# Staggered recurrence steps, one block-diagonal product for the layer 1 logits, and gate activations by bank

## What was changed

The slots get a new order, in which the pairs are staggered and one pair ends at a time; the last pair's second and third step follow each other. The parts of the two sides of the layer 1 terms are laid at partitions 0 and 32; VectorE multiplies the second side into a block-diagonal operand by head, once for each graph, and one product over the mask then gives both terms of four heads. The activations of r and z are told of by themselves, ahead of that of hn, and wait for the step before to be done; three pairs of buffers are shared. The leanings of the scheduler are other numbers.

```diff
-SLOTS = [(k + s, i) for k in range(0, PAIRS, NS) for i in range(LAYERS) for s in range(NS)]
+SLOTS = ([(0, 0), (1, 0), (0, 1), (1, 1), (0, 2), (2, 0), (1, 2)]
+         + [t for p in range(2, PAIRS - 1) for t in ((p, 1), (p + 1, 0), (p, 2))] + [(PAIRS - 1, 1), (PAIRS - 1, 2)])
...
-NODE = sorted([("agg", g) for g in range(len(SLOTS))] + [("turn", g) for g in range(len(SLOTS))], key=lambda t: 2 * t[1] + (3 if t[0] == "turn" else 0))
+def node_place(t):
+
+    kind, g = t
+    alone = g + 1 < len(SLOTS) and SLOTS[g + 1][0] == SLOTS[g][0]
+    return 2 * g + (0 if kind == "agg" else 1 if alone else 3)
+
+
+NODE = sorted([(kind, g) for kind in ("agg", "turn") for g in range(len(SLOTS))], key=node_place)
...
-            task("act", ("gates_u", g, c), 1074, of("pe", "gates_u", g, c, GATES - 1), of("dve", "biases"), *last)
-            task("dve", ("gates_u", g, c), 800, of("act", "gates_u", g, c, lag=LAT - 358), *last[:1])
+            task("act", ("gates_rz", g, c), 720, of("pe", "gates_u", g, c, 1), of("dve", "biases"), *last)
+            task("act", ("gates_hn", g, c), 360, of("pe", "gates_u", g, c, GATES - 1), of("act", "gates_rz", g, c, lag=0))
+            task("dve", ("gates_u", g, c), 800, of("act", "gates_hn", g, c), *last[:1])
...
-        tr, tz, hn, pre, nn, dd = ([sb(f"{n}_{c}", [P, TOK]) for c in range(KC)]
-                                   for n in ("tr", "tz", "hn", "pre", "nn", "dd"))
+        tr, tz, hn = ([sb(f"{n}_{c}", [P, TOK]) for c in range(KC)] for n in ("tr", "tz", "hn"))
+        pre, nn, dd = hn, tr, hn
...
+        by_head = per_stream("by_head", lambda n: [P, H, P], BF16)
...
+                settle(pool.memset(rows[s][:], 1.0))
...
-                w = 2 * H if layer == 1 else 2
-                src = terms[s][:, 0:n, :] if layer == 1 else h2[s][:, 0:n, D:L2C]
-                to = parts[s][:, 0:n, 0:3 * w].rearrange("p n (a b) -> p n a b", a=3)
-                left = rest[s][:, 0:n, 0:w]
...
+                if layer == 1:
+                    sides = "p n (s h) -> p n s h"
+                    src = terms[s][:, 0:n, :].rearrange(sides, s=2)
+                    left = rest[s][:, 0:n, :].rearrange(sides, s=2)
+                    to = [parts[s][:, 0:n, 0:2 * SIDE].rearrange(sides, s=2)[:, :, :, H * a:H * (a + 1)] for a in range(3)]
...
-                if gate == GATES - 1:
+                if gate:
                     last.then_inc(gates_filled[c], 1)
...
                     k, half = divmod(u, 2)
+                    pe.wait_ge(spread[s], nth(q, k, graphs=1))
                     row = rows[s][:, k, :]
 
                     pe.matmul(bank[:], ident_b[:], neg1[p][:, g0 + k, :].unsqueeze(1).to_broadcast([P, HU, P]),
                               start=True, stop=False, skip_group_check=True)
-                    pe.matmul(bank[:], row, sel16[:, HU * half:HU * (half + 1), :].rearrange("r a b -> r (a b)"),
-                              start=False, stop=False, skip_group_check=True)
-                    for h in range(HU):
-                        last = pe.matmul(bank[:, h * P:(h + 1) * P], sel16[:, H + HU * half + h, :], row,
-                                         start=False, stop=(h == HU - 1), skip_group_check=True)
-                    return last
+                    return pe.matmul(bank[:], row, by_head[s][:, HU * half:HU * (half + 1), :].rearrange("r a b -> r (a b)"),
+                                     start=False, stop=True, skip_group_check=True)
...
-                act.wait_ge(gates_filled[c], g + 1)
+                act.wait_ge(gates_filled[c], 2 * g + 1)
+                if g:
+
+                    act.wait_ge(h_ready[c], g)
                 act.activation(tr[c][:], bank3(gates_rz[c], 2)[:, 0, :], ACT.Tanh, bias=half_b[:, c:c + 1], scale=0.5)
+                act.activation(tz[c][:], bank3(gates_rz[c], 2)[:, 1, :], ACT.Tanh,
+                               bias=half_b[:, KC + c:KC + c + 1], scale=0.5).then_inc(z_ready[c], 1)
+
+            def gate_hn(g, c):
+                act.wait_ge(gates_filled[c], 2 * (g + 1))
                 act.activation(hn[c][:], bank3(gates_ih[c], 2)[:, 1, :], ACT.Identity,
                                bias=half_bh[:, 2 * KC + c:2 * KC + c + 1], scale=0.5).then_inc(r_hn_ready[c], 1)
...
-                dve.memset(sel16[:], 0.0)
+                for s in range(NSTR):
+                    dve.memset(by_head[s][:], 0.0)
...
-                dve.tensor_copy(sel16[0:6 * H], pick16[:].unsqueeze(2).to_broadcast([6 * H, 2 * H, P]))
+                for s in range(NSTR):
+                    dve.tensor_copy(by_head[s][0:3 * H], pick[0:3 * H, :].unsqueeze(2).to_broadcast([3 * H, H, P]))
...
+            def spread_heads(q, k):
+
+                s = STREAM[q]
+                if k:
+                    dve.wait_ge(att_filled[s], filled(q, at(q, 1, "X", 2 * k - 1)))
+                else:
+                    dve.wait_ge(*drained(q, at(q, 1, "R")))
+                side = slice(SIDE, SIDE + 3 * H)
+                dve.tensor_tensor(by_head[s][2 * SIDE:2 * SIDE + 3 * H], rows[s][side, k, :].unsqueeze(1).to_broadcast([3 * H, H, P]),
+                                  pick[side, :].unsqueeze(2).to_broadcast([3 * H, H, P]), ALU.mult).then_inc(spread[s], 1)
```

More of the change, by code:

```diff
@@ L36 @@
 SLOPE = 0.2
+SIDE = 32
 EPS = 1e-5
@@ L107 @@
 FILL = 0.9
+SPREAD = 640
 SMALL_PRODUCT = 56
@@ L110 @@
 IDENT_READY = 1600
-LEAN = [[1849060, -783638, -6515738], [2535094, -2783905, -5768258], [-313736, 67244, -2168820], [-7035160, -520822, 2302105], [3816452, -6511932, -2603951], [-5834053, 2796377, -2453728], [1243313, 702122, 2404943], [-2659354, 1428812, 2228406], [-427301, -4355595, -3233944]]
-PAIR_LEAN = [-20024, 596435, -2109744, -2212246, -7189736, 2699971, -47706, -6363526]
+LEAN = [[3320515, 2030351, 3867094], [-124112, -2295751, -1973259], [-1937156, 2137773, 3453204], [5904228, 1194662, 2475966], [-1316305, -218720, -2704447], [1625233, 2989972, -6591751], [188459, 1788456, 1156670], [-1045902, 289570, 2260734], [1386755, 3806524, -3515811]]
+PAIR_LEAN = [-1276859, -770106, -1199322, -1254354, -2299639, 373344, -2232406, -24337]
 LOADS = (["wT_0", "wih_0", "wih_1", "wih_2", "xT_0", "vectors", "whh_0", "whh_1", "whh_2", "x_0", "adj_0", "xT_1", "x_1", "adj_1", "wT_1", "wT_2", "bias1"]
@@ L222, in tasks @@
                     if g:
-                        deps += [of("dve", "gates_u", g - 1, c), of("act", "gates_u", g - 1, c)]
+                        deps += [of("dve", "gates_u", g - 1, c), of("act", "gates_rz", g - 1, c)]
                         deps += [of("pe", "gates_h", g - 1, KC - 1, GATES - 1, lag=0)]
@@ L293, in tasks @@
                 deps += [of("dve", "negs", p), att("act", (layer, "R", 0))]
+                if layer == 1:
+                    deps += [of("dve", "spread", q, u // 2)]
             if kind == "Y":
@@ L303, in tasks @@
                 deps += [att("dve", (2, "X", 0), 2)]
-            spent = {"T": cost(0, 218), "P": 748 if layer == 1 else 718, "R": cost(20, 56), "X": 690 if layer == 1 else cost(20, 168),
+            spent = {"T": cost(0, 218), "P": 748 if layer == 1 else 718, "R": cost(20, 56), "X": 450 if layer == 1 else cost(20, 168),
                      "Y": 436 if layer == 1 else cost(0, 109), "O": 660, "A": 218 if layer == 1 else cost(0, 432)}[kind]
@@ L322, in tasks @@
                 drain[b] = me("act")
+                if layer == 1:
+                    for k in range(n):
+                        task("dve", ("spread", q, k), SPREAD, me("act") if not k else of("pe", "att", q, POS[n][1, "X", 2 * k - 1], 0))
             elif kind == "X" and layer == 1:
@@ L385, in leaning @@
         return LEAN[q][CONTENT[ITEMS[q][2]][j][0] - 1]
-    if what in ("norm0", "apply0"):
+    if what in ("norm0", "apply0", "spread"):
         return LEAN[arg[0]][0]
-    if what in ("agg", "gates_h", "gates_u", "gru", "split", "turn"):
+    if what in ("agg", "gates_h", "gates_u", "gates_rz", "gates_hn", "gru", "split", "turn"):
         return PAIR_LEAN[SLOTS[arg[0]][0]]
@@ L483, in graph_layers @@
         ident_b = sb("ident_b", [P, P], BF16)
-        pick16 = sb("pick16", [6 * H, 2 * H])
+        pick = sb("pick", [P, H])
         pick2 = sb("pick2", [6, 2])
-        sel16 = sb("sel16", [P, 2 * H, P], BF16)
         sel2 = sb("sel2", [P, 2, P], BF16)
@@ L579, in graph_layers @@
             sems(n, NSTR) for n in ("att_filled", "xT_hi_ready", "parts_ready", "mtop_ready", "summed", "prob_ready"))
-        exp_ready, less_ready, y0_ready, added, normed, stored = (
-            sems(n, NSTR) for n in ("exp_ready", "less_ready", "y0_ready", "added", "normed", "stored"))
+        exp_ready, less_ready, spread, y0_ready, added, normed, stored = (
+            sems(n, NSTR) for n in ("exp_ready", "less_ready", "spread", "y0_ready", "added", "normed", "stored"))
         att_drained = [sems(f"att_drained_{s}", len(banks[s])) for s in range(NSTR)]
@@ L749, in cut_terms @@
                 pool.wait_ge(*drained(q, at(q, layer, "P", n - 1)))
```

(34 more changed lines are left out.)

## The computation

```python
# layer 0, three steps
m = jnp.einsum('bnd,de->bne', h, weight[i])
aggr = jnp.einsum('bst,bsd->btd', A, m)
r = jax.nn.sigmoid(i_r + h_r)
z = jax.nn.sigmoid(i_z + h_z)
n = jnp.tanh(i_n + r * h_n)
h = (1.0 - z) * n + z * h
...
# layer 1, eight heads
logit = lf[:, :, None, :] + ls[:, None, :, :]
logit = jax.nn.leaky_relu(logit, negative_slope=ALPHA)
logit = jnp.where(G[..., None] == 1, logit, NEG_INF)
attn = jax.nn.softmax(logit, axis=2)
out = jnp.einsum('bijh,bjhc->bihc', attn, h)
```

## The kernel as it stood

| | us |
|---|---|
| timed, median of 3 runs (lowest to highest) | 423.34 (423.21 to 423.46) |
| the profiled execution's own time | 423.63 |
| its span, slowest of 8 cores | 421.8 (419.2 to 421.8) |
| PE busy | 404.5 (96%) |
| weight loads (PEld) | 378.2 (90%) |
| DVE busy | 263.8 (63%) |
| ACT busy | 272.4 (65%) |
| POOL busy | 179.6 (43%) |

### Profiler output for the unedited kernel

The page is one execution under the profiler, slowest core; times in us unless marked ns, Lnnn a source line. Parts: engine busy times, 40 slices in busy tenths (PEclk is TensorE's granted clock), DMA queues, the critical chain, the costliest instruction groups (busy, mean ns, idle before and its releaser), DMA issues.

```text
span 421.8 us, 9836 instructions; the slowest of 8 cores (419.2 to 421.8 us)
## 1 busy us (share of the span) xinstructions
PE 404.5 (96%) x3619; PEld 378.2 (90%) x3637; DVE 263.8 (63%) x676; ACT 272.4 (65%) x792; POOL 179.6 (43%) x425
## 2 busy tenths in 40 slices
PE   7999999999999999999999999999999999999993
PEld 6889999998889999999999899899999997888882
DVE  4676554458457565675655483948556576678864
ACT  2433544346896653664599765557687589998793
POOL 1022324345305753555544152474734333238575
PEclk9999999999999999999999999999999999999997
DMA  7840000022000000220000000000000000000002
GB/s 196 235 132 2 2 1 2 2 62 64 2 2 2 0 2 7 57 64 2 26 27 2 2 2 2 2 2 2 25 27 3 2 0 2 2 2 2 2 2 101
DMA packets 6815, 11.26 MB, mean 27 GB/s; under 512 B 880, under 2 KB 2288, under 8 KB 6768
## 3 DMA queue, kind: packets, MB, share of 16 engines
q1 hardware_dynamic: 6768, 10.63, 8.6%
HBM read 8.53 MB, written 2.10 MB: 25 GB/s over the span
## 4 chain that ended last, share of the span: by engine, by line
PE 69%; POOL 7%; DVE 7%; ACT 6%; DMA 5%; issue 3%; SPq 2%; POOLq 0%; DVEq 0%
PE gates_rz L785 9%; PE gates_rz L786 8%; PE gates_rz L787 8%; PE gates_ih L785 5%; PE gates_ih L787 4%; PE gates_ih L786 4%; PE node_bank L861 3%; PE att_bank L998 3%; DMA bias<-in_proj_b 3%; PE att_bank L1023 2%; PE node_bank L913 2%; PE att_bank L785 2%; PE att_bank L803 2%; PE att_bank L1006 2%; PE att_bank L975 2%
## 5 line engine op out<-in xcount | busy, mean ns | idle before, releaser
L706 POOL TENSOR_TENSOR dd<-h_feat,nn 128x256 f32<-128x256 f32 x48 | 35.9, 754 | 92.0 <-ACT nn L1071 91.9
L785 PE MATMUL gates_rz<-h_hi,whh_hi 128*128 128x256 f32 x192 | 57.9, 302 | 0.8 <-issue 0.8
L785 PE MATMUL gates_rz<-u_hi,wc_hi 128*128 128x256 f32 x192 | 57.0, 297 | 0.1
L1060 ACT ACTIVATE tr<-gates_rz,half_b 128x256 f32<-128x256 f32 x48 | 22.6, 470 | 49.6 <-PE gates_ih L787 49.2
L786 PE MATMUL gates_rz<-h_lo,whh_hi 128*128 128x256 f32 x192 | 53.7, 280 | 0.0
L787 PE MATMUL gates_rz<-h_hi,whh_lo 128*128 128x256 f32 x192 | 53.7, 280 | 0.0
L786 PE MATMUL gates_rz<-u_lo,wc_hi 128*128 128x256 f32 x192 | 53.6, 279 | 0.0
L787 PE MATMUL gates_rz<-u_hi,wc_lo 128*128 128x256 f32 x192 | 53.6, 279 | 0.0
L1100 ACT ACTIVATE prob<-prob,mtop 128x128 f32<-128x128 f32 x128 | 49.8, 399 | 2.0 <-DVE mtop L1309 1.6
L1309 DVE TENSOR_REDUCE mtop<-prob 128x4 f32<-128x512 f32 (+2 forms) x50 | 28.4, 571 | 27.4 <-ACT prob L1095 27.1
L1243 DVE SCALAR_TENSOR_TENSOR pre<-tr,hn 128x256 f32<-128x256 f32 x48 | 21.4, 446 | 37.9 <-ACT hn L1061 37.9
(11 more groups left out here) (243 smaller groups left out, 1305.8 us busy)
## 6 DMA issues: line engine op xcount, KB each, us to landing
h_feat<-in_xT SPq DMA_DIRECT2D x8, 256.0 KB, 6.0
x_in<-in_x SPq DMA_DIRECT2D x8, 256.0 KB, 6.8
out<-result SPq DMA_DIRECT2D x7, 256.0 KB, 2.0
adj_in<-in_adj SPq DMA_DIRECT2D x8, 128.0 KB, 6.6
y<-in_wT SPq DMA_DIRECT2D x2, 256.0 KB, 5.7
xn<-in_wih SPq DMA_DIRECT2D x2, 256.0 KB, 6.2
y<-in_whh SPq DMA_DIRECT2D x2, 256.0 KB, 7.2
below<-in_wih SPq DMA_DIRECT2D x1, 256.0 KB, 3.5
```

The source lines that it names most:

```text
L706: pool.tensor_tensor(dd[c][:], h_feat[r][:, c, :], nn[c][:], ALU.subtract).then_inc(d_ready[c], 1)
L785: pe.matmul(o, w_hi, x_hi, start=start, stop=False, skip_group_check=True)
L1060: act.activation(tr[c][:], bank3(gates_rz[c], 2)[:, 0, :], ACT.Tanh, bias=half_b[:, c:c + 1], scale=0.5)
```

## Measured

The kernel now needs 2.2% more time.

The changed kernel takes 433.45 us (median of 4 runs) against 423.32 us before: a ratio of 1.0225, 95% interval 1.0203 to 1.0246, so 9.5 us slower. The profiled execution took 432.12 us with a span of 430.0 us on its slowest core; the other cores lie between 425.8 and 428.9 us, before between 419.2 and 421.8.

What follows compares the result with a forecast made beforehand. It took TensorE as the bound up to about 355 us, then ScalarE for a while. Sum: 423.3 - 5.6 (products) + 1 (spreading) - 4 (order), about 414.5 us, range 404 to 421.

Steps and rivals of the forecast that it cites:

- TensorE saves 5.6 us in the saturated part: Layer 1 logit tiles up to about 355 us: dropping four narrow products saves 0.20 us in each of 28 tiles.
- The spreading costs 1 us: 16 added VectorE products of 1,024 columns, 0.6 to 0.7 us each, 11 us in all, were to add 1 us.
- the late chains: Chains late in the kernel, each lengthened some 0.7 us by a spreading product; the source of the plus 1 us.
- an engine with room: VectorE, 64% busy in the stretch shown, was to take the 11 us of spreading, adding 1 us through late chains.
- The constants grow by 3 us and fit: At the start, about 3 us more constants were to fit into the 4.25 us that VectorE idles behind them.
- The new order gives 4 us: Pairs 4 and 6 finish recurrences sooner, banks drain earlier; against the last pair's latency, minus 4 us net.
- less attention would be left: Pairs 4 and 6 finish recurrences sooner, leaving less attention where ScalarE is full; part of the minus 4 us net.
- The exposed latency: In the slower case, the last pair's last two steps stand exposed for about 6 us; pair 6's attention must fill it.
- The way to slower, near 427 us: Exposed last steps and spreads delaying logits add some 4 us more, eat the saving, end near 427; slower 0.08.
- logits delayed behind queued VectorE work: Part of the slower case: spreads delay logits behind queued VectorE work; with the exposed steps, some 4 us more.

## Review

### Why the prediction was wrong

The main cause of the slower time is the product by which VectorE builds the block-diagonal operand. It takes 1.217 us, 16 times. In the changed kernel with its buffers put back on multiples of 64 bytes (430.3 us), cutting this product to 283 ns, with nothing else touched, gave 422.8 us: 7.4 us. Two smaller causes stand beside it. The new slot order, with the split gate activations and the shared buffers, costs 3.7 us by itself (426.7 us with the old products, 423.1 before). The placement of the buffers, 32 bytes past a multiple of 64, costs 2.6 us in the changed kernel (432.9 to 430.3 us; 2.0 by the ratios to the kernel before) and 2.1 put into the kernel before. With all but one head's spreading cut, the new product was worth 3.9 us in the changed order (426.7 to 422.8). So the sum as measured is +3.7 (order) - 3.9 (product with short spreading) + 7.4 (its length) + 2.6 (placement), 9.8 us. These four steps lead from one kernel to the other, so that they add up to its loss is no further proof.

The prediction's sum, which makes 414.7 us, had two wrong terms: plus 1 us for the spreading, where 7.4 were measured, and minus 4 for the order, where it cost 3.7. The placement was not in it.

- *TensorE saves 5.6 us in the saturated part.* The products shrank by more, 8.3 us over all tiles, but TensorE's work is not its time. Its idle time, summed in front of its instructions, is 13.8 to 16.8 us by core in the changed kernel and 8.3 to 10.6 before. A TensorE that is 99% busy is the limit only as long as nobody hands it work later than before, and this change made VectorE do just that. In the stretch of 300 to 350 us it stood idle 0.6 us before and 2.2 after; 1.5 of these are one wait for VectorE's xT_lo, which the new order with the old products has as well.
- *The spreading costs 1 us.* This is the step that failed for the larger part of the loss. Its length was read off a cast of 2,048 columns in 1.22 us, as half of that, 0.6 to 0.7 us. A product of two operands of which one repeats each element runs at half the cast's rate: from 283 ns for 128 columns to 1217 for 1,024 it is 1.04 ns a column, where the casts go from 674 ns (1,024) to 1.22 us (2,048), 0.53 ns a column. The Trainium skill, "VectorE: DVE Perf Modes", section "Mode 2×_1P — pack two bf16 into one 32-bit read", asks for 16-bit elements at a step of one. The repeated operand here is float32 at a step of zero, and the trace agrees with the lower rate, 1.04 ns a column. The Trainium skill, "VectorE: DVE Perf Modes", section "The TRN2 errata — SBUF-src ops pay a fixed extra latency per instruction", has (N + 151) / 0.96 ns for a float32 addition of two operands, by which 1,024 columns would be an estimated 1,224 ns. The trace agrees with 1217.

  The larger half of the miss is the price of a VectorE microsecond. 14.9 us less of spreading (16 times 0.934) gave back 7.4 us of the kernel in the new order and 16.3 in the old (440.5 to 424.3 us). VectorE works through its list in a fixed order, so the recurrence's own steps, the next layer's inputs and the logits stand behind each spreading: one from 104.66 to 106.06 us is followed without a pause by the gate steps, up to the u_lo at 108.09 for which TensorE then waits. The prediction charged the spreading only to the late chains. With it short, the last turn of the recurrence starts 7.0 us earlier (371.0 to 364.0 us on the mean of the cores) and what follows takes 1.1 us less, so the cost lay in the recurrence. Calling VectorE "an engine with room", at 64% busy, was the wrong reading; what counts is who waits for what comes next in its queue. The scheduler was misled too: its cost for the spreading is 640 ns.
- *The constants grow by 3 us and fit.* They grew by 4 (to 8.8 us, before to 4.7) and fitted: the next operation starts at 8.84 us, before at 8.98.
- *The new order gives 4 us.* This step failed too: with the old products it cost 3.7. With the full spreading the changed kernel's order is 10.3 us better than the old one into which the spreading was put afterwards (430.3 against 440.5 us), so the 3.7 us hold beside the old products only. That less attention would be left was right: from the last turn to the end of the span it is 57 us in the changed kernel (373.2 to 430.0) and 68 before (353.8 to 421.8). But the recurrence ends 19 us later. Its last two aggregations and last turn, timeline of TensorE of the changed kernel:

```profile
331.62 1.06 PE L882 MATMUL node_bank<-edges,h_node 128*128 128x128 f32 x8
...
354.65 1.11 PE L882 MATMUL node_bank<-edges,h_node 128*128 128x128 f32 x8
...
373.19 0.63 PE L934 MATMUL node_bank<-ident,h_feat 128*128 128x128 f32 x4 [0.51 <-DVE h_feat L1282]
```

  The last step starts 23.0 us behind the one before it, 15.2 before the change (320.4 to 335.6), and 65 small filling products lie before the last turn where there were 9. The exposed latency that the prediction named as a risk of 6 us on the slower side came, at 7.8 us, and pair 6's attention did not fill it. With the old products the order shows the same 23 us (324.5 to 347.6 on a core without a fall of the clock), so this is the order's and not the spreading's. Over the eight cores the last turn starts at 352.5 us before, at 367.2 with the order alone and at 370.8 in the changed kernel.
- *The way to slower, near 427 us.* It named both mechanisms, the exposed steps and logits delayed behind queued VectorE work, and priced the second at 4 us; the chance of slower was put at 0.08.
- *Not in the prediction:* the placement, and a TensorE clock that falls on some cores. On core 4 it fell from 2.4 to 1.2 GHz for 3.4 us from 42.1 us on, after some us in which products of 2 and 16 columns stood among the full ones:

```profile
39.19 1.03 PE L843 MATMUL att_bank<-vectors,result 128*128 128x2 f32 x8
...
40.88 0.95 PE L843 MATMUL att_bank<-vectors,result 128*128 128x2 f32 x8
41.69 1.67 PE L882 MATMUL node_bank<-edges,x_in 128*128 128x128 f32 x8
```

  The aggregation, 1.06 us at the full clock, takes 1.67. Half of 3.4 us is an estimated 1.7 us lost on that core, and the slowest core sets the time: it was the only one of the eight with such a fall and the slowest. The other seven ran the same work without a fall, so what set it off stays open. The kernel before has none until its end. Such falls are in the measured terms too: in the profiled execution of the new order with the old products (427.7 us) the cores without one in mid-run took 421.6 to 424.0 us and those with two 425.2 to 426.0, so some 2 us of that execution's loss are theirs.

What stays open: why the product, with the spreading nearly gone, gives 3.9 of the 8.3 us in the new order and none in the old, where most of it became waiting of TensorE; how much of the 7.4 us goes through GpSimd, whose products became shorter with the spreading; and how much of the order's 3.7 us is the last pair's exposed step alone, since the split gate activations, the shared buffers and falls of the clock went with it.

### What to carry to other kernels

Work moved from a saturated engine to an in-order one with "room" is paid at the rate at which that engine's queue delays others: here 0.5 us of kernel for each microsecond on a VectorE that was 63% busy, in a schedule that knew of the work, and 1.1 in one that did not (some of it by falls of the clock). Price an operation by a row of the same form (two operands, repeated elements), not by a cast or copy of the same size. And when constants or buffers change size, look at the address of what lies behind them.

### What the runs showed of the hardware

- **Where a buffer starts sets the distance of products.** With the recurrence's buffers 32 bytes past a multiple of 64, its 256-column products start about 118 ns apart in every step; on multiples of 64 the mean of a step goes from 113.6 ns to 117.8. Put into the kernel before, the shift made that kernel 2.1 us longer. The weights did not move; which of the other buffers does it was not tried.
- **VectorE's spreading makes GpSimd slower.** With the full length (1217 ns) GpSimd's two-operand products take 782 and 790 ns, with the short one (283 ns) 748 and 763, at the same addresses; GpSimd's busy time falls from 187.1 to 179.8 us. The Trainium skill, "SBUF — State Buffer", section "Who interferes with whom", says that a VectorE instruction with two inputs in SBUF contends with a GpSimd instruction that reads SBUF. The two runs agree.
- **A fall of TensorE's clock hits single cores.** In the changed kernel one core of eight fell to 1.2 GHz for 3.4 us in mid-run; with the new order and the old products four cores did, three of them twice.
